# Biases written into PSUM by ScalarE, and another order of the norm steps at the joint

### Which function is being tuned?

```python
def attn(x, ...):                       # x: (8, 2048, 1024)
    x = _ln(x, ln1_w, ln1_b)
    qk = _silu(x @ Wqk.T + bqk)
    v = _silu(x @ Wv.T + bv)            # bv: (2048,), the V bias
    ...                                 # quadratic (groups of 64) and linear attention on v
    gate = _silu(x @ Wg.T + bg)
    out = gate * (qo + lo)
    out = out @ Wo.T + bo               # bo: (1024,), the output bias
    return _ln(out, ln2_w, ln2_b)

def ffn(x, ...):
    h = x @ Wq(W_fc).T + b_fc + 2 * (x @ A_fc.T) @ B_fc.T      # rank 16
    h = _gelu_exact(h)
    return h @ Wq(W_proj).T + b_proj + 2 * (h @ A_proj.T) @ B_proj.T

x = x + _layernorm(attn(_layernorm(x)))
x = x + _layernorm(ffn(_layernorm(x)))
```

### What does the change do?

For V groups 1 to 3, ScalarE copies the bias (now broadcast to 128 partitions in `BVB`) into each bank before the matmuls, which then accumulate onto it (`start=False` throughout). Output projection tiles 3 to 15 get their bias in the same way from `BRW`, right after the eviction that frees the tile. `BVB` lies where the norm weights `LN2W` and `LN2B` were, and these are now loaded after the last V bias was copied. The coefficients of step 16 are made on GpSimd too (`LN_ACT` from 17 to 16), the eviction of the rank-16 product stands inside norm step 15 instead of behind it, and norm steps 16 to 19 each follow a pair of `h_out` instead of step 16 preceding them all. The vector engine's steps 17 to 19 and the queue's transposes move with them.

```diff
--- before.py
+++ after.py
@@ -71,7 +71,7 @@
 
 LN_STEPS = NT + 4
 
-LN_ACT = NT + 1
+LN_ACT = NT
 
 
 def ln_slots(i):
@@ -220,6 +220,7 @@
         pos[0] += (size + 31) // 32 * 32
         return t
 
+    BVB = at("BVB", E, BF16, pos[0])
     LN2W = const("LN2W", D, BF16)
     LN2B = const("LN2B", D, BF16)
     T1 = const("T1", 1024, BF16)
@@ -273,6 +274,7 @@
 
     ld_s = sm("ld_consts")
     brw_s = sm("ld_v_bias")
+    bvb_s = sm("ld_v_bias_all")
     bo_s = sm("ld_out_bias")
     ln2_s = sm("ld_ln2")
     lor_s = sm("ld_lora1")
@@ -321,6 +323,8 @@
     tab_s = sm("sincos")
     qkev_s = sm("qk_out")
     vev_s = sm("v_out")
+    vseed_s = sm("v_bias_in_psum")
+    oseed_s = sm("out_bias_in_psum")
     gev_s = sm("gate_out")
     ub_s = sm("head_affine")
     lkvev_s = sm("linkv_out")
@@ -409,8 +413,8 @@
 
 
             ahead = {("f", 4): range(0, 7), ("f", 5): range(7, 9),
-                     ("f", 6): range(9, 11), ("f", 7): range(11, 13),
-                     ("f", 9): (13,), ("f", 11): (14,), ("f", 13): (15,)}
+                     ("f", 6): range(9, 11), ("f", 7): (11,), ("f", 9): (12,),
+                     ("f", 11): (13,), ("f", 13): (14,), ("f", 15): (15,)}
             for n in range(4, len(order)):
                 for u in ahead.get(order[n], ()):
                     transpose_z2(u)
@@ -488,8 +492,8 @@
             g.memset(ATT[:, :], 0.0).then_inc(ms_s, 1)
             rstd(4, 0, 4)
             rstd(5, 4, 8)
-            g.dma_start(out=LN2W[:, :], in_=ln2w_h).then_inc(ln2_s, 16)
-            g.dma_start(out=LN2B[:, :], in_=ln2b_h).then_inc(ln2_s, 16)
+            g.dma_start(out=BVB[:, :], in_=bv_h.broadcast_to([128, E])
+                        ).then_inc(bvb_s, 16)
             g.dma_start(out=AFC[:, :], in_=afc_h).then_inc(lor_s, 16)
             g.wait_ge(vmm_s, 16)
             g.dma_start(out=WA[:, :], in_=wv_h[1]).then_inc(wv_s[1], 16)
@@ -499,9 +503,8 @@
             g.dma_start(out=WC[:, :], in_=wv_h[2]).then_inc(wv_s[2], 16)
             g.wait_ge(vmm_s, 32)
             g.dma_start(out=WA[:, :], in_=wg_h[3]).then_inc(wg_s[3], 16)
-            for r in range(2):
-                g.dma_start(out=BRW[32 * r:32 * r + 1, :], in_=bo_h
-                            ).then_inc(bo_s, 16)
+            g.dma_start(out=BRW[:, :], in_=bo_h.broadcast_to([128, D])
+                        ).then_inc(bo_s, 16)
             g.wait_ge(att_s, 4)
             g.wait_ge(rope_s, 16)
             g.wait_ge(gmm_s, 40)
@@ -514,6 +517,9 @@
             g.dma_start(out=WC[:, :], in_=wo_h[2]).then_inc(wo_s, 16)
             g.wait_ge(lkvmm_s, 8)
             g.dma_start(out=WOL[:, :], in_=wo_h[3]).then_inc(wo3_s, 16)
+            g.wait_ge(vseed_s, 48)
+            g.dma_start(out=LN2W[:, :], in_=ln2w_h).then_inc(ln2_s, 16)
+            g.dma_start(out=LN2B[:, :], in_=ln2b_h).then_inc(ln2_s, 16)
 
             g.wait_ge(pamm_s, 56)
             for t in range(4):
@@ -523,8 +529,8 @@
             g.dma_start(out=BFCT[:, :], in_=bfct_h).then_inc(bf_s, 16)
             for u in range(NT):
                 xb = XB[u % 4][:, :]
-                if u == NT - 1:
-                    ln_coefs(LN_ACT)
+                if u >= NT - 2:
+                    ln_coefs(u + 2)
                 g.wait_ge(olnev_s, u + 1)
                 g.wait_ge(xb_s[u % 4], 16 * (u // 4 + 1))
                 g.tensor_tensor(out=xb, in0=xb, in1=OL[u % 2][:, :], op=OP.add
@@ -537,7 +543,7 @@
                     g.wait_ge(z2ev_s, t - 3)
                     g.wait_ge(st_s[t % 4], 16 * (t // 4))
                     x_again(t)
-            for i in range(LN_ACT + 1, LN_STEPS):
+            for i in range(LN_ACT + 2, LN_STEPS):
                 ln_coefs(i)
             g.wait_ge(womm_s, NT)
             g.dma_start(out=APJ[:, :], in_=apj_h).then_inc(late_s, 16)
@@ -594,18 +600,21 @@
 
             def v_pair(gr, k, pr):
 
+
+
+
                 w = (WA, WA, WC, WB)[gr]
-                if pr == 0:
-                    if k == 0:
-                        pe.wait_ge(wv_s[gr], 16)
-                        if gr:
-                            pe.wait_ge(lkvev_s, 2 * gr)
-                    if gr or k:
-                        pe.wait_ge(vev_s, 16 * gr + 4 * k)
+                if k == 0 and pr == 0:
+                    pe.wait_ge(wv_s[gr], 16)
+                if gr:
+                    pe.wait_ge(vseed_s, 16 * (gr - 1) + 4 * k + 2 * pr + 2)
+                elif pr == 0:
+                    if k:
+                        pe.wait_ge(vev_s, 4 * k)
                     for tt in range(4):
                         rw = 32 * tt
                         pe.matmul(bank(tt), ONES[rw:rw + 1, :],
-                                  BV[rw:rw + 1, gr * 512:(gr + 1) * 512],
+                                  BV[rw:rw + 1, 0:512],
                                   start=True, stop=False)
                 for tt in (2 * pr, 2 * pr + 1):
                     for c in range(ND):
@@ -613,7 +622,8 @@
                             bank(tt),
                             y_at(k // 2, c, (k % 2) * 512 + tt * 128, 128),
                             w[:, c * 512:(c + 1) * 512],
-                            start=False, stop=c == ND - 1)
+                            start=False, stop=c == ND - 1,
+                            skip_group_check=gr > 0)
                     m.then_inc(vmm_s, 1)
 
             def gate_item(gr, k, e):
@@ -679,14 +689,15 @@
                 if t == 2:
                     pe.wait_ge(gev_s, 64)
                 elif t >= 3:
-                    pe.wait_ge(zev_s, t - 2)
+                    pe.wait_ge(oseed_s, t - 2)
                 ps = PP[t % 3]
-                for nh in range(2):
-                    pe.matmul(ps[:, nh * 512:(nh + 1) * 512],
-                              ONES[32 * nh:32 * nh + 1, :],
-                              BRW[32 * nh:32 * nh + 1,
-                                  nh * 512:(nh + 1) * 512],
-                              start=True, stop=False)
+                if t < 3:
+                    for nh in range(2):
+                        pe.matmul(ps[:, nh * 512:(nh + 1) * 512],
+                                  ONES[32 * nh:32 * nh + 1, :],
+                                  BRW[32 * nh:32 * nh + 1,
+                                      nh * 512:(nh + 1) * 512],
+                                  start=True, stop=False)
                 for ei in range(16):
                     if t == 0 and ei == 12:
                         pe.wait_ge(wo3_s, 16)
@@ -694,7 +705,8 @@
                     for nh in range(2):
                         m = pe.matmul(ps[:, nh * 512:(nh + 1) * 512], lhs,
                                       wo_at(ei)[:, nh * 512:(nh + 1) * 512],
-                                      start=False, stop=ei == 15)
+                                      start=False, stop=ei == 15,
+                                      skip_group_check=t >= 3)
                 m.then_inc(womm_s, 1)
 
             def y_transpose0():
@@ -799,7 +811,7 @@
             attend(3, 1, 0)
             attend(3, 1, 2)
             pe.wait_ge(wo_s, 48)
-            pe.wait_ge(bo_s, 32)
+            pe.wait_ge(bo_s, 16)
             wo_tile(0)
             attend(3, 2, 0)
             wo_tile(1)
@@ -983,6 +995,16 @@
                                             4 * c2 + hidx + 1]
                                  ).then_inc(ub_s, 1)
 
+            def v_seed(gr, k, tt):
+
+                if k:
+                    a.wait_ge(vev_s, 16 * gr + 4 * k + tt - 3)
+                elif tt < 2:
+                    a.wait_ge(lkvev_s, 2 * gr)
+                a.activation(out=bank(tt),
+                             in_=BVB[:, gr * 512:(gr + 1) * 512], func=ident
+                             ).then_inc(vseed_s, 1)
+
             def v_out(gr, k):
                 for tt in range(4):
                     n = 16 * gr + 4 * k + tt
@@ -991,6 +1013,10 @@
                     a.activation(out=V[:, t * 512:(t + 1) * 512],
                                  in_=bank(tt), func=AF.Silu
                                  ).then_inc(vev_s, 1)
+                    if gr and k < 3 and tt:
+                        v_seed(gr, k + 1, tt - 1)
+                if gr and k < 3:
+                    v_seed(gr, k + 1, 3)
 
             def gate_out(gr, k, e):
                 n = GATE_AT[gr, k, e]
@@ -1059,6 +1085,11 @@
                     a.activation(out=LINKV[:, m2 * 512:(m2 + 1) * 512],
                                  in_=bank(m2), func=ident, scale=1.0 / T
                                  ).then_inc(lkvev_s, 1)
+                if gr == 0:
+                    a.wait_ge(bvb_s, 16)
+                if gr < 3:
+                    for tt in range(4):
+                        v_seed(gr + 1, 0, tt)
                 g0, g1, g2 = GATE_FILL[gr]
                 if gr == 0:
                     a.wait_ge(rope_s, 16)
@@ -1088,6 +1119,9 @@
                     a.wait_ge(ab_s, k_ab.n)
                 else:
                     a.wait_ge(lnp_s, 2 * (i - LN_ACT) + 2)
```

(20 more changed lines are left out.)

### Where does the old version spend its time?

One profiled execution on the slowest core, in us unless ns is written; L12 is line 12 of the kernel. 1 busy time (PEld: TensorE's weight loads), 2 busy tenths in 40 slices (PEclk: granted clock), 3 DMA queues, 4 the chain that ended last, 5 costly groups with the idle time before them and its releaser, 6 DMA issues.

```text
span 961.9 us, 13487 instructions; the slowest of 8 cores (956.2 to 961.9 us)
## 1 busy us (share of the span) xinstructions
PE 926.3 (96%) x4864; PEld 421.6 (44%) x4864; DVE 499.9 (52%) x853; ACT 321.6 (33%) x438; POOL 101.5 (11%) x127
## 2 busy tenths in 40 slices
PE   2989999999999999999999999999999999999996
PEld 1444444444444444344434444444444444444443
DVE  7788665606606448788986667404214433112212
ACT  3766642232232222455663233012104233311011
POOL 4110000000000000444450000001000000000000
PEclk9999999999999999999999999999999999999999
DMA  8834667677844593457689778703014443001111
GB/s 202 191 117 120 177 172 205 186 173 160 255 112 153 67 148 96 107 112 135 135 201 294 259 237 257 250 1 132 34 66 158 138 152 112 1 26 40 66 66 45
DMA packets 53410, 133.63 MB, mean 139 GB/s; under 512 B 21600, under 2 KB 22240, under 8 KB 51808
## 3 DMA queue, kind: packets, MB, share of 16 engines
q1 hardware_dynamic: 43104, 97.14, 34.1%
q0 software_dynamic: 9952, 35.48, 17.4%
q10 hardware_dynamic: 288, 0.14, 0.1%
HBM read 134.66 MB, written 12.58 MB: 153 GB/s over the span
## 4 chain that ended last, share of the span: by engine, by line
PE 83%; DVE 10%; DMA 3%; issue 2%; ACT 1%; DVEq 0%; SPq 0%; ACTq 0%
PE PP L837 22%; PE PP L877 22%; PE PP L612 10%; PE PP L629 10%; PE PP L695 5%; PE PP L642 3%; DMA STG<-x 3%; DVE ST L1186 3%; PE PP L661 3%; DVE ST L1188 2%; PE PP L888 1%; PE PP L668 1%; PE PP L854 1%; DVE ZT L1449 1%; PE PP L866 1%
## 5 line engine op out<-in xcount | busy, mean ns | idle before, releaser
L837 PE MATMUL PP<-Y,WB 128*128 128x512 bf16 x1024 | 228.4, 381 | 2.1 <-ACT H L1118 2.1
L877 PE MATMUL PP<-WPJ,H 128*128 128x512 bf16 x840 | 185.4, 379 | 0.0
L837 PEld LDWEIGHTS PP<-Y,WB 128*128 128x128 bf16 x1024 | 98.0, 98 | 124.4 <-issue 12.0
L877 PEld LDWEIGHTS PP<-WPJ,H 128*128 128x128 bf16 x840 | 81.9, 98 | 99.7 <-issue 1.3
L1118 ACT ACTIVATE H<-PP,COLS,QS 128x1024 bf16<-128x1024 f32 x64 | 73.6, 1200 | 144.0 <-PE PP L854 143.9
L1379 DVE TENSOR_SCALAR STG<-STG,QS 128x1024 f32<-128x1024 f32 x96 | 72.7, 757 | 85.7 <-PE PP L837 72.2
L1186 DVE BATCH_NORM_STATS2 ST<-PP 128x6 f32<-128x512 f32 x31 | 21.5, 694 | 152.9 <-PE PP L899 141.0
L1350 DVE TENSOR_TENSOR U<-PP,U 128x512 bf16<-128x512 f32 x64 | 42.8, 691 | 97.9 <-ACT U L999 65.3
L1333 DVE TENSOR_REDUCE MXP<-STG 128x1 f32<-128x1024 f32 x64 | 75.7, 1212 | 14.3 <-DMA STG<-wpj 9.2
L991 ACT ACTIVATE V<-PP 128x512 bf16<-128x512 f32 x64 | 37.4, 595 | 91.6 <-PE PP L612 91.6
L999 ACT ACTIVATE U<-PP,COLS 128x512 bf16<-128x512 f32 x64 | 43.9, 686 | 63.2 <-PE PP L629 62.9
(11 more groups left out here) (161 smaller groups left out, 1021.6 us busy)
## 6 DMA issues: line engine op xcount, KB each, us to landing
STG<-wfc SPq DMA_DIRECT2D x96, 512.0 KB, 4.8
STG<-wpj SPq DMA_DIRECT2D x64, 512.0 KB, 5.4
STG<-x SPq DMA_DIRECT2D x16, 512.0 KB, 9.2
out<-OUT POOLq DMA_DIRECT2D x15, 512.0 KB, 3.0
XB<-x POOLq DMA_DIRECT2D x16, 256.0 KB, 5.2
scr_x<-XB POOLq DMA_DIRECT2D x16, 256.0 KB, 3.6
X2T<-scr_x POOLq DMA_DIRECT2D x16, 256.0 KB, 4.1
WA<-wv POOLq DMA_DIRECT2D x2, 1024.0 KB, 14.6
```

What stands on the lines that cost most here:

```text
L837: m = pe.matmul(ps[:, nh * 512:(nh + 1) * 512], WF[:, (o1 % 4) * 1024 + c * 128: (o1 % 4) * 1024 + (c + 1) * 128], y_at(h, c, nh * 512, 51 ...
L877: pe.matmul(ps[:, nh * 512:(nh + 1) * 512], H[:, f * 1024 + i * 128: f * 1024 + (i + 1) * 128], wpj_at(f)[:, nh * 512:(nh + 1) * 512], sta ...
```

### What were the times without the change?

| | before |
|---|---|
| median of 3 runs | 964.65 us (962.05 to 965.54) |
| the profiled execution | 963.46 us, span 961.9 us |
| PE (TensorE matmul) busy | 926.3 us, 96% |
| DVE (vector engine) busy | 499.9 us, 52% |
| ACT (ScalarE) busy | 321.6 us, 33% |
| POOL (GpSimd) busy | 101.5 us, 11% |
| granted TensorE clock of the cores | 0.994 to 0.998 |
| DVE in the stretch 400 to 475 us | 65.75 us busy of 75 |
| ACT in the stretch 400 to 475 us | 43.34 us busy of 75 |

### Did it help?

Run time went down by 0.84%.

| | before | after |
|---|---|---|
| median | 964.54 us (4 runs, 962.05 to 965.54) | 956.15 us (4 runs, lowest 955.75) |
| the profiled execution | 963.46 us, span 961.9 us | 955.75 us, span 954.2 us |
| PE / ACT busy | 926.3 / 321.6 us | 913.7 / 358.4 us |

The ratio is 0.9916, 95% interval 0.9897 to 0.9934: 8.1 us faster (964.54 x 0.0084). One execution of the changed kernel, 1132.38 us, was disturbed and is not in the ratio.

What follows compares the result with a forecast made beforehand. TensorE was taken as the limit, except late norm steps paced by the vector engine and ScalarE's eviction at the feed-forward joint. Gains of 4.9 (V stages) and 5.5 us (projection and joint) made 10.4, giving 954.3 us, range 951.0 to 959.5.

Steps and rivals of the forecast that it cites:

- 4.9 for the V stages: V stages: 12 bias sets leave a TensorE without idle time, ScalarE has room to write them; all 4.9 us gained.
- 5.5 for the projection and the joint: Joint to the feed-forward part: TensorE gets H about 5.5 us earlier through ScalarE's new order and earlier norm steps.
- 0.41 us per set: Cost on TensorE of a bias pair, read from a projection tile of 7.34 us, also used for V's 12 sets.
- the pairs removed behind norm step 7 only let TensorE wait elsewhere: Output projection: the vector engine paces norm steps 7 to 15, so bias pairs removed after their start give no direct gain.
- the prediction had 1.7: Output projection: faster matmuls before norm step 7 start the vector engine's chain about 1.7 us earlier.
- new waits of 1 to 2 us: Joint: TensorE waits for the rank-16 tile and the third bank, covered because it arrives there earlier still.
- The feared losses: Norm steps: late norm weights and ScalarE falling behind, some 1.5 us in each of 13 steps, about 973 us; slower 0.05.

### Why was the prediction right, and which term was too large?

The forecast was 954.3 us, the measured time 956.15; faster was right. The sum of 10.4 us was 4.9 for the V stages and 5.5 for the projection and the joint; 8.1 us came (6.4 to 9.9 by the interval of the ratio). By stages, measured between fixed matmuls in the traces, it was 7.9: 5.2 from the V stages and 2.7 from all the rest. The V term was right, with its reason; the other was twice too large. That the time lies in the range all the same is owed to the width of the range (951.0 to 959.5 us).

**The main cause of the gain is the V stages.** Each of the 12 chunks opened with four rank-1 bias matmuls on TensorE; by the starts of the rows a chunk went from 9.96 us to 9.52. From the first linkv product to the last the stages took 198.7 us before and 193.5 after, 5.2 us, on every core and in every kernel that had ScalarE write the V biases (193.5 to 193.7), and 198.7 or 198.8 in the one that did not. With that part alone the kernel took 7.7 us less than before, with everything but that part 3.8 us less. The 7.7 us are more than the part is worth: by the stages of that run about 2.5 us came because fewer cores fell to the lower of TensorE's two clock levels behind waits of nearly the same length, for a reason that no run shows. The prediction had 4.9 and gave the reason rightly: TensorE had no idle time, ScalarE had.

**A set of rank-1 matmuls is no sum of matmuls.** The prediction counted 0.41 us per set, not four or two times 0.216. It had read 0.33 us between the start of a set of four and the next matmul, and 0.41 for a pair from the length of a whole projection tile, and took the second for both without saying why. The 12 sets of four gave 0.43 each, so that choice was the better one.

**That the pairs removed behind norm step 7 only let TensorE wait elsewhere was right.** The 13 pairs shortened the stretch from the last attention matmul to lora1, the first product of the feed-forward part, by 4.6 us. But with their biases put back on TensorE the kernel was 1.9 us slower by its times (the intervals overlap), 0.5 us faster by the sum of its median stages, and 3.0 us slower between cores that kept the full clock, where 13 x 0.41 = 5.3 would be the full price: the stretch behind the start of lora1 became 3.8 us shorter. The vector engine's norm steps pace this stretch: from step 7 to step 12 they take 38.2 us with and without the pairs, and the pairs taken away in front of step 7 let them start 1.6 us earlier, where the prediction had 1.7. The other 1.3 of the 3.0 us are no work on TensorE either: with the pairs back, a pass of the vector engine in front of the column that TensorE waits for ran beside an addition of GpSimd and took 2.42 us, where 0.69 is usual.

**The term that was too large is the 5.5 us of the projection and the joint.** The prediction took the time by which TensorE gets H, the evicted feed-forward columns, earlier as the gain of the kernel. The mechanism was there: after the change no matmul waits for H, and on core 5 the column that had waited for it starts 11.3 us earlier counted from the first linkv product, 6.1 us without the 5.2 of V. But of this only 2.7 us reached the end by stages: 5.0 in the projection, less 1.9 in the stretch behind it and 0.4 at the very end. The prediction looked at ScalarE's order alone at the joint. The vector engine quantises weight column 4 (the fifth of the feed-forward part) only after norm step 16; with H early, TensorE now arrives there before the column is ready, waits 2.08 us, and in 7 of 8 cores then runs some matmuls at the lower clock, another 1.7 us. The prediction allowed for new waits of 1 to 2 us and named two of them, for the rank-16 tile and for the third bank; only the second came, with 0.93 us, and this third one it did not name. With column 4 quantised before step 16 and nothing else moved, the kernel ran at 0.9875 of the time of before where it had 0.9918 (both with plain copies in place of the transposing transfers): 4.1 us came back. By stages the projection and the joint are then worth 6.4 us (822.6 before, 811.0 in that kernel, less the 5.2 of V), above the 5.5 of the forecast. Most of the wait goes with GpSimd's additions: the two f32 passes in front of the column took 1.85 and 1.23 us beside them, where 0.75 is usual, by this estimate 1.6 of the 2.08 us. No run took the additions away.

**How little was left of the joint's order** shows in the run with the old order put back: 0.4 us slower than the new one, with intervals that overlap almost wholly. The old order waits 2.43 us for the rank-16 tile and 2.71 for H, 5.1 together; the new one 0.93 and 2.08 and 1.7 at the lower clock, 4.7 together. Between cores that kept the full clock the new order is 1.7 us shorter, and that is what the lower clock takes back.

**The feared losses did not come, save on two cores.** The prediction feared norm weights that land too late and a ScalarE that falls behind the vector engine, together about 973 us. ScalarE's norm step with the extra bias write kept up: in the stretch 400 to 475 us core 5 had it busy 53.02 of 75 us. The late norm weights held the vector engine's first norm step on the slowest core until 349.05 us, 1.6 us after that tile's last matmul, and on core 0 by 0.7 us; there TensorE's wait at projection tile 5 was 3.34 us and on core 0 2.91, on the six others 2.10, against 1.7 before. The 0.4 us more on those six fits the bias pair that no longer fills the time. On the slowest core also a weight transfer that landed 12 us after its issue made TensorE wait 3.43 us at 518 us; no other core had that, core 3 had 1.17 us.

What stays open: why the same wait is followed by the lower clock on some cores and not on others, and why the last addition starts 0.4 us later in every kernel with the new order of the joint. All biases of this case are zero, so no run here shows that a bias other than zero, written by ScalarE, is still in the sum after the matmuls.

### What carries over to other kernels?

When one wait on a path is removed, find for the same matmul the next operand that arrives last, on every engine that feeds it: here H, the rank-16 tile, a free bank, and a quantised weight column that was only 2 us behind. Work that is moved off a busy engine is worth its full time only where that engine is the one that others wait for (V stages: 5.2 of 5.2 us); in a stretch paced by another engine most of it returns as waits (projection: of 5.3 us 1.9 were left by the times, 3.0 on cores at the full clock). And a short wait can cost nearly twice its length through the clock behind it.

### What did the runs show of the hardware?

- The lower clock came after waits of 1.7 to 3.4 us and stretched the matmuls behind them by 1.7 us each time, but it did not always come: after the 2.1 us wait for column 4 in 7 of 8 cores of the changed kernel, 5 of 8 with copies in place of transpositions and 8 of 8 with V's biases on TensorE; after 1.8 us for H in none of 8; after 0.93 and 1.13 us never. In the kernel before, with 2.1 us, in 4 of 8. A longer wait did not make it surer: it stayed away after 3.34 us on core 6 of the changed kernel, and with the old order at the joint after 2.4 us in 7 of 8 cores and after 2.6 to 2.7 in all seven that waited so long.
- The vector engine's f32 pass over 128 x 1024 took 1.85 us at 474.46 and 1.23 at 482.05 where 0.75 is usual. The first began while GpSimd's add of two tiles ran (473.64 to 475.76). The Trainium skill ("Trainium Architecture — The Big Picture", What this means for kernel authors) says that these two engines contend for a shared pair of ports, which is an exclusive lock; the trace agrees for these passes: each ended 0.55 us after the add it had met, not 0.75 after its own start. The statistics rows beside the same adds kept their usual 0.67 to 0.68 us. With this pass and that of column 4 itself, the column came 1.6 us later than passes of 0.75 us would have let it (an estimate: 1.10 + 0.48).
- Two or four rank-1 matmuls of 512 columns in different row groups cost TensorE 0.41 to 0.43 us as a set, 0.33 of it between their start and that of the next matmul (222.46 and 222.79 on core 5 before).
